# An attention and expert kernel: the first projection in contraction halves, its bias as a product of one row, its halves split straight from PSUM, and group 1 normalised by two engines

**Profile.** How to read it: one execution, slowest core, us unless ns; L and a number is a source line. 1 busy time by engine, 2 the same in 40 slices (tenths; PEclk the granted TensorE clock), 3 DMA queues, 4 the chain that set the end, 5 groups by cost and what they waited for, 6 DMA issues and landing times.

```text
span 1009.5 us, 26092 instructions
## 1 busy us (share of the span) xinstructions
PE 998.6 (99%) x9837; PEld 698.9 (69%) x9837; DVE 902.2 (89%) x1547; ACT 783.5 (78%) x924; POOL 92.6 (9%) x99
## 2 busy tenths in 40 slices
PE   8999999999999999999999999999999999999997
PEld 5666677777777777777777776675677777777775
DVE  8898899899899899999999989778888898898898
ACT  5886788988998998898898884548677667668662
POOL 2322000000000000000000000017400000000001
PEclk9999999999999999999999999999999999999999
DMA  8221000100110010020020024154100000000001
GB/s 302 87 43 41 1 2 0 45 19 0 42 21 0 21 42 0 0 63 0 0 63 0 0 60 149 37 172 155 56 2 21 21 0 21 21 0 21 0 22 42
DMA packets 57037, 40.15 MB, mean 40 GB/s; under 512 B 32096, under 2 KB 55456, under 8 KB 56608
## 3 DMA queue, kind: packets, MB, share of 16 engines
q1 hardware_dynamic: 56096, 39.31, 12.8%
q10 hardware_dynamic: 896, 0.30, 0.1%
HBM read 24.88 MB, written 7.37 MB: 32 GB/s over the span
## 4 chain that ended last, share of the span: by engine, by line
PE 94%; DVE 4%; issue 1%; ACT 0%; DMA 0%; POOL 0%; POOLq 0%; DVEq 0%
PE sc L663 31%; PE sc L940 16%; PE acc L799 8%; PE acc L801 7%; PE acc L800 7%; PE acc L999 4%; PE acc L1001 4%; PE acc L1000 4%; PE acc L675 2%; PE acc L677 2%; PE acc L679 2%; PE sc L652 2%; PE sc L695 1%; PE acc L958 1%; PE acc L960 1%; PE acc L961 1%
## 5 line engine op out<-in xcount | busy, mean ns | idle before, releaser
L1442 DVE TENSOR_TENSOR zbuf<-sc,lw 128x1024 f32<-128x1024 f32 x128 | 156.4, 1222 | 43.2 <-PE sc L663 37.4
L1106 ACT ACTIVATE zbuf<-zbuf 128x1024 f32<-128x1024 f32 x128 | 134.8, 1053 | 75.2 <-DVE zbuf L1442 74.9
L663 PE MATMUL sc<-xtTl,xnTh 128*128 (+1 forms) x480 | 142.8, 379 | 0.0
L663 PE MATMUL sc<-xtTh,xnTh 128*128 (+1 forms) x480 | 142.8, 379 | 0.0
L663 PE MATMUL sc<-xtTh,xnTl 128*128 (+1 forms) x480 | 142.7, 379 | 0.0
L940 PE MATMUL sc<-xtTh,vmat 128*128 (+1 forms) x504 | 139.5, 379 | 0.0
L1114 ACT ACTIVATE ebuf<-zbuf 128x1024 f32<-128x1024 f32 x128 | 135.3, 1057 | 4.0
L1505 DVE SCALAR_TENSOR_TENSOR phl<-ebuf,zbuf 128x1024 f16<-128x1024 f32 x96 | 116.8, 1216 | 0.2
L799 PE MATMUL acc<-vmat,phl 128*128 (+1 forms) x576 | 116.9, 221 | 0.0
L800 PE MATMUL acc<-vmat,phl 128*128 (+1 forms) x576 | 116.5, 219 | 0.0
L801 PE MATMUL acc<-vmat,phl 128*128 (+1 forms) x576 | 116.3, 220 | 0.0
(11 more groups left out here) (310 smaller groups left out, 2829.8 us busy)
## 6 DMA issues: line engine op xcount, KB each, us to landing
xres<-in_L_attn_x_dram SPq DMA_DIRECT2D x8, 512.0 KB, 7.2
xn_f<-in_L_attn_x_dram SPq DMA_DIRECT2D x14, 256.0 KB, 3.0
lw<-in_L_ffn_w_dram SPq DMA_DIRECT2D x14, 256.0 KB, 5.2
out_dram<-xres SPq DMA_DIRECT2D x7, 512.0 KB, 2.9
x1keep<-xn_f SPq DMA_DIRECT2D x6, 512.0 KB, 2.6
xres<-x1keep SPq DMA_DIRECT2D x12, 256.0 KB, 5.1
xnTh<-in_L_ffn_w_dram SPq DMA_DIRECT2D x8, 256.0 KB, 4.4
xnTl<-in_L_ffn_w_dram SPq DMA_DIRECT2D x8, 256.0 KB, 6.3
```

The lines of the kernel that those rows point to most:

```text
L663: mm = pe.matmul(sc[:, u, s, :], tr(jm, h, k, (2 * u + s) * P, P), tr(im, b, k, 0, IB), start=(i == 0 and k == 0), stop=(i == 2 and k == K ...
L1106: act.activation(zbuf[:, u], zbuf[:, u], ACT.Tanh).then_inc(tanh_ok, 1)
L1442: ve.tensor_tensor(zbuf[:, u].rearrange("p (s c) -> p s c", s=2), sc[:, u], lwpair(b, jp), ALU.mult).then_inc(z_ok, 1)
```

**Starting point.**

- time, median of 3 runs: 1011.11 us (1011.09 to 1011.44)
- the profiled execution's own time: 1011.29 us
- its span in the trace: 1009.5 us
- TensorE busy (matmul): 998.6 us, 99%
- VectorE busy: 902.2 us, 89%
- ScalarE busy: 783.5 us, 78%
- GpSimd busy: 92.6 us, 9%
- chain that ended last, TensorE's share: 94%

**Task.**

```python
x = L0_attn_x                                   # (1, 4096, 256)
xn = layernorm(x)
x_tran = xn @ W + b                             # W (256, 256)
w = exp(tanh((x_tran @ xn.T) * lw))             # lw[i,j] = 1/(|i-j| + 1e-7), 0 on the diagonal
w = w * (1 - eye); w = w / (w.sum(-1) + 1e-7)
x = x + layernorm(w @ xn)
x = x + layernorm(ffn(layernorm(x)))            # mean over tokens -> top 2 of 8 experts, gelu
```

**Change tried.** The first projection runs in the order contraction half 0, then 1, each product waiting only for the piece that it needs; the copy of the transposed high half is made in two pieces. Its bias is put into PSUM first, by a product in float32 of a row of b with a row of the constant 16 (the scale of W), between the first and the last part of a shorter warm-up (32 and 8 transposes instead of 64). ScalarE writes the high half of the first projection straight from PSUM, and VectorE the low half, in place of a biased float32 tile, two casts and two subtractions. Of group 1's four tiles ScalarE normalises two and VectorE two. The other groups' projections are as before, their counts shifted.

```diff
+            def first_bias():
+                pe.wait_ge(row_one, 1)
+                pe.wait_ge(row_in, 16)
+                for m in range(KD):
+                    pe.matmul(sc[:, 1, m, :], brow[:, m * P:(m + 1) * P], scale_row, start=True, stop=False,
+                              skip_group_check=True)
+            def first_xt_product():
+                pe.wait_ge(w_hi, 1)
+                for m in range(KD):
+                    for n, (wp, xp, k) in enumerate(((Wh, xnTh, 0), (Wl, xnTh, 0), (Wh, xnTh, 1), (Wl, xnTh, 1), (Wh, xnTl, 0), (Wh, xnTl, 1))):
+                        if m == 0 and n == 0:
+                            pe.wait_ge(tp_first, 1)
+                        if m == 0 and n == 1:
+                            pe.wait_ge(w_lo, 1)
+                        if m == 0 and n == 2:
+                            pe.wait_ge(tp_hi, 1)
+                        if m == 0 and n == 4:
+                            pe.wait_ge(tp_lo, 1)
+                        mm = pe.matmul(sc[:, 1, m, :], wp[:, k, m * P:(m + 1) * P], tr(xp, 0, k, 0, IB),
+                                       start=False, stop=(n == 5), skip_group_check=True)
+                    mm.then_inc(xt_ok, 1)
...
-            warm_up(WARM, 1)
+            warm_up(WARM // 2, 0)
+            first_bias()
+            warm_up(WARM // 8, 0)
...
-            pe.wait_ge(w_hi, 1)
-            pe.wait_ge(w_lo, 1)
-            xt_product(0)
+            first_xt_product()
...
         @block.scalar
+            act.dma_start(brow, b_d.rearrange("(a n) -> a n", a=1)).then_inc(row_in, 16)
...
+            def first_high():
+                for m in range(KD):
+                    act.wait_ge(xt_ok, m + 1)
+                    act.activation(backward(xtTh, m), sc[:, 1, m, :], ACT.Copy, scale=1.0 / WSCALE).then_inc(first_hi, 1)
...
-            act.activation(xnTh[:, 0:BLK], tdst(0, 0), ACT.Copy).then_inc(tp_hi, 1)
-            act.wait_ge(small_in, 48)
-            xt_bias(0)
-            x_norm(1)
+            act.activation(xnTh[:, 0:IB], tdst(0, 0)[:, 0:IB], ACT.Copy).then_inc(tp_first, 1)
+            act.activation(xnTh[:, IB:BLK], tdst(0, 0)[:, IB:BLK], ACT.Copy).then_inc(tp_hi, 1)
+            first_high()
+            x_norm(1, range(HP))
             v_hi(1, 1)
...
         @block.vector
+            ve.memset(scale_row, WSCALE).then_inc(row_one, 1)
...
-            def xt_half(g, m):
-                ve.wait_ge(xtf_ok, KD * g + m + 1)
-                ve.tensor_copy(tr(xtTh, g, m, 0, IB), xtf[:, m * IB:(m + 1) * IB]).then_inc(xt_hi, 1)
-                xt_low(g, m)
+            def first_low(m):
+                ve.wait_ge(first_hi, m + 1)
+                ve.scalar_tensor_tensor(out=backward(xtTl, m), in0=sc[:, 1, m, :], scalar=1.0 / WSCALE, in1=backward(xtTh, m),
+                                        op0=ALU.mult, op1=ALU.subtract).then_inc(first_lo, 1)
...
             x_stats(1, 1)
-            xt_half(0, 0)
+            first_low(0)
+            first_low(1)
             x_shift(1)
-            xt_half(0, 1)
+            for t in range(HP, TB):
+                ins = ve.tensor_scalar(xtile(1)(t), xtile(1)(t), mv[:, 1, t, 0:1],
+                                       rstd[:, 1, t:t + 1], ALU.subtract, ALU.mult)
+            ins.then_inc(xn_two, 1)
```

More of the change, by code:

```diff
@@ L138, in program @@
         hbias = sb("hbias", [P, TB])
+        brow = ebuf[0:1, 1, 0:D]
+        scale_row = ebuf[0:1, 0, 0:IB]
         Wf = zbuf[:, 0, 0:KD * D].rearrange("p (k n) -> p k n", k=KD)
@@ L244, in program @@
         tp_hi = sem("tp_hi")
+        tp_first = sem("tp_first")
+        row_in = sem("row_in")
+        row_one = sem("row_one")
+        first_hi = sem("first_hi")
+        first_lo = sem("first_lo")
+        xn_two = sem("xn_two")
         tp_lo = sem("tp_lo")
@@ L318, in tr, with backward @@
             return buf[:, bass.ds(g * BLK + k * IB + c, n)]
+        def backward(buf, m):
+            return bass.AP(buf, m * IB + IB - 1, [[NB * BLK, P], [-1, IB]])
         def tdst(g, part):
@@ L724, in block0_step @@
                 pv(0, 2 * g - 2, 0, start=first, fresh=first)
-                pe.wait_ge(xtf_ok, KD * (g + 1))
+                pe.wait_ge(xtf_ok, KD * g)
                 scores(0, g, 1, wait_z=False)
@@ L753, in first_scores @@
                 return mm
-            pe.wait_ge(xt_hi, 1)
+            pe.wait_ge(first_hi, 1)
             first_scores(0, xnTh, xtTh, start=True)
             first_scores(0, xnTl, xtTh)
-            pe.wait_ge(xt_lo, 1)
+            pe.wait_ge(first_lo, 1)
             first_scores(0, xnTh, xtTl)
-            pe.wait_ge(xt_hi, KD)
+            pe.wait_ge(first_hi, KD)
             first_scores(1, xnTh, xtTh)
             first_scores(1, xnTl, xtTh)
-            pe.wait_ge(xt_lo, KD)
+            pe.wait_ge(first_lo, KD)
             first_scores(1, xnTh, xtTl, stop=True).then_inc(scores_ok, 1)
-            pe.wait_ge(xtf_ok, KD)
             for s in range(2):
@@ L777, in _ @@
             pv(0, NP - 3, 1)
-            pe.wait_ge(xt_hi, KD * NB)
-            pe.wait_ge(xt_lo, KD * NB)
+            pe.wait_ge(xt_hi, KD * (NB - 1))
+            pe.wait_ge(xt_lo, KD * (NB - 1))
             for u in range(2):
@@ L1063, in v_hi @@
                 act.wait_ge(xn_ok, g + 1)
+                if g == 1:
+                    act.wait_ge(xn_two, 1)
                 act.activation(vblock(g, 0, D), xblock(g), ACT.Copy).then_inc(vh_ok, 1)
@@ L1073, in xt_bias @@
             def xt_bias(g):
-                if g > 0:
-                    act.wait_ge(xt_lo, KD * g)
+                if g > 1:
+                    act.wait_ge(xt_lo, KD * (g - 1))
                 for m in range(KD):
@@ L1084, in xt_high, with x_norm @@
                 for m in range(KD):
-                    act.wait_ge(xtf_ok, KD * g + m + 1)
+                    act.wait_ge(xtf_ok, KD * (g - 1) + m + 1)
                     act.activation(tr(xtTh, g, m, 0, IB), xtf[:, m * IB:(m + 1) * IB], ACT.Copy).then_inc(xt_hi, 1)
-            def x_norm(g):
+            def first_high():
+                for m in range(KD):
+                    act.wait_ge(xt_ok, m + 1)
+                    act.activation(backward(xtTh, m), sc[:, 1, m, :], ACT.Copy, scale=1.0 / WSCALE).then_inc(first_hi, 1)
+            def x_norm(g, ts=range(TB)):
                 act.wait_ge(shift_ok, max(g - 1, 1))
-                for t in range(TB):
+                for t in ts:
                     ins = act.activation(xres[:, TB * g + t, :], xres[:, TB * g + t, :], ACT.Identity,
@@ L1162, in _ @@
             softexp(1, 1, fresh=True)
+            act.wait_ge(small_in, 48)
             xt_bias(1)
@@ L1208, in step @@
                     if b == 1:
-                        act.wait_ge(xt_lo, KD * NB)
+                        act.wait_ge(xt_lo, KD * (NB - 1))
                     (drain if b - 1 < MB else drain_mixed)(b - 1)
@@ L1426, in xt_low @@
             def xt_low(g, m):
-                ve.wait_ge(xt_hi, KD * g + m + 1)
+                ve.wait_ge(xt_hi, KD * (g - 1) + m + 1)
                 ve.tensor_tensor(tr(xtTl, g, m, 0, IB), xtf[:, m * IB:(m + 1) * IB], tr(xtTh, g, m, 0, IB),
                                  ALU.subtract).then_inc(xt_lo, 1)
-            def xt_half(g, m):
-                ve.wait_ge(xtf_ok, KD * g + m + 1)
-                ve.tensor_copy(tr(xtTh, g, m, 0, IB), xtf[:, m * IB:(m + 1) * IB]).then_inc(xt_hi, 1)
-                xt_low(g, m)
+            def first_low(m):
+                ve.wait_ge(first_hi, m + 1)
+                ve.scalar_tensor_tensor(out=backward(xtTl, m), in0=sc[:, 1, m, :], scalar=1.0 / WSCALE, in1=backward(xtTh, m),
+                                        op0=ALU.mult, op1=ALU.subtract).then_inc(first_lo, 1)
             def weigh(b, jp, u):
```

**Predicted.** The kernel was to gain only what block 0's second step gains on TensorE: scores 0.6 us earlier, mostly given back at VectorE's weighing, 0.15 us remaining, perhaps 0.1 more. Forecast 1010.9 us, range 1010.2 to 1012.1.

**Outcome.** New time over old: 1.0019, so close to no change.

The changed kernel takes 1013.25 us (median of 21 runs, 1011.43 to 1015.41), the kernel before 1011.14 us (median of 21). The ratio is 1.0019, 95% interval [1.0013, 1.0025]: slower by 2.1 us, beyond the upper end of the forecast range. The profiled execution took 1013.31 us, with a span of 1011.5 us against 1009.5 us.

What follows compares the result with a forecast made beforehand.

Steps and rivals of the forecast that it cites:

- the second step of block 0: TensorE's row at 19.61 us; the kernel was to end earlier only by as much as this starts earlier.
- the strongest way to the other side: Warm-up: the two products take longer or leave TensorE slow, first transposes 1 to 3 us late, kernel 1013 us.
- under 1.1 us each they fit: Warm-up: two float32 products of 512 columns fit the 2.2 us freed by dropping 24 of 64 transposes.
- TensorE's scores 0.6 us earlier: Block 0: first scores start at about 12.8 instead of 13.26 us, run without gaps, end some 0.6 us earlier.
- the first weighing on VectorE: VectorE's first weighing of scores, at 16.27 us before, was to move by only 0.1 to 0.2 us.
- 0.15 us would remain: Gain left after most of TensorE's 0.6 us is given back at the weighing; perhaps 0.1 more at first value product.
- The sum: VectorE's work before the first weighing: 0.84 us of casts removed against 0.69 us of normalised tiles added.

**Why the prediction was wrong.**

**The main cause.** The changed kernel puts two bias products of a single row into the warm-up (the transposes of an identity that TensorE runs ahead of its first real work) in place of 24 of its 64 transposes. In the execution traced, TensorE then stays at 1.2 GHz until 13.5 to 13.8 us, where it had risen to 2.4 GHz between 6.5 and 7 us. The products themselves take 3.7 us at the low rate, so the first transposes start at 10.27 instead of 7.98 us, and the transposes and the first four of the twelve projection products behind them run at half the rate. First scores, first weighing and the second step are all late by 2.1 to 2.2 us, and the kernel ends 2.1 us later. With products of the same type, passes and columns but of all 128 rows in their place, the kernel took 1010.41 us instead of 1013.25; with eight float16 products of one row it took 1014.21 us. So it is neither float32 nor the number of passes. What is left is the single row, or the constant row that is streamed with it in both slow kinds; these two were not varied apart. Neither of the two kernels used for this comparison computes the bias, and one is fast and the other slow, so its absence is not the cause either.

**What the prediction had right.** It said that the kernel can end earlier or later only by as much as the second step of block 0 moves on TensorE. The step moved by 2.12 us, the end by 2.1 us; and in all six kernels that were traced beside the one before, from 0.6 us earlier to 2.6 us later at that step, the execution's own time moved with it to within 0.3 us. It named as the strongest way to the other side that the two products take longer, or leave TensorE slow, with 1013 us; that is what happened, at 1013.25 us. It held this unlikely: it gave slower by over 0.2% a chance of 0.06, and put 1012.1 us as the upper end.

**The step that failed.** The prediction gave the two products the 2.2 us that 24 transposes had taken, "under 1.1 us each they fit", with no row for such a product, and took for granted that TensorE's rate would rise as before. Each took 1.9 us, because the rate did not rise. At the high rate they would have fitted: where they came behind 48 transposes, both together took 1.98 us. The length alone did no harm: the products of all rows took 2.9 us, 0.7 us more than the 2.2 us, and that kernel took 1010.41 us. The sign was in the profile of before: 64 transposes in 5.82 us is 0.091 us each, and the traces have 0.106 us at the low and 0.056 us at the high rate, so the rate rose only late among them, and the warm-up was still doing its work when the products were to replace part of it.

**The shorter warm-up has a share.** With the products left out and nothing in their place, the kernel took 1012.01 us, with runs from 1010.31 to 1013.46 us; with the 64 transposes back, 1010.44 us. So of the 2.8 us between this and the changed kernel some 1.6 us came with the 24 missing transposes alone, and 1.2 us more with the products of one row in their place. The transposes were not idle filling: until the rate has risen, what stands in for them must raise it as they do.

**A size that was off.** For the rest of the change the prediction had TensorE's scores 0.6 us earlier and the first weighing on VectorE only 0.1 to 0.2 us earlier, so that 0.15 us would remain. Without the bias products and with the full warm-up, the weighing came at 15.63 instead of 16.27 us, and the kernel took 1010.44 instead of 1011.15 us, 0.7 us less. The sum had set 0.84 us of casts against 0.69 us of normalising and left out two waits of VectorE itself in the kernel before, which the reordering also removes: 0.27 us for the scores, and 0.17 us for GpSimd's part of the normalising:

```profile
14.11 0.16 DVE L1423 SCALAR_TENSOR_TENSOR shift<-mv,rstd 128x4 f32<-128x4 f32 x1 [0.17 <-POOL rstd L547]
```

With them the sum is 0.84 - 0.69 + 0.17 + 0.27 = 0.59 us, against 0.64 measured. The rest of the change was worth about 0.7 us; the products of one row and the shorter warm-up together then cost 1013.25 - 1010.44 = 2.8 us.

**The spread.** The changed kernel's runs lie between 1011.43 and 1015.41 us, those with products of all rows between 1010.22 and 1010.79 us. The executions traced differ in when the rate rises (between 10.2 and 11.6 us with 40 transposes and no products, 13.5 to 13.8 us in the changed kernel, 13.9 to 14.7 us with float16 products), and their own times follow it (1011.17, 1013.31 and 1014.18 us). They are not the only kind. The mean granted clock is 0.999 or 1.000 in nine of the changed kernel's 21 runs, the traced one among them (1013.08 to 1014.18 us). In the other twelve it is 0.996 to 0.998: six took 1011.43 to 1012.12 us, three 1013.15 to 1013.27 us, three 1015.12 to 1015.41 us. It was 0.998 too in the traced execution with the products behind 48 transposes, where the rate had risen before the products and fell again between 10 and 11 us. So in those twelve the rate probably rose earlier than in the traced one and fell once or more; none of them was traced, and this stays open.

The Trainium skill (TensorE: Matmul & The Clock Gate, "What's actually happening") says that the warm-up is a budget of time and not of a number of matmuls, and that whatever is issued first runs at the lower rate. The kernel before agrees: its rate rose within the 64 transposes, between 6.5 and 7 us. The changed kernel does not: in the execution traced TensorE was busy without a gap from 2.23 us to 13.5 us and was still at 1.2 GHz. There it also counted which matmuls it was given.

**What to carry to other kernels.**

Work that is put into a warm-up in place of the warming instructions has to raise the clock as they did; time it by the spacing of equal matmuls in front of it and behind it, not by whether TensorE is busy. Products of one row are best kept away from a place where the rise of the rate depends on them. Products of all rows did no harm there (1010.41 us), but they were of an identity; the bias itself as a product of all rows was not run. When the work of one engine is summed against its work before, its waits go into the sum too.

**What was not expected of the hardware.**

- TensorE was busy for 11 us and stayed at 1.2 GHz, when 3.7 us of it were products of a single row (two in float32, or eight in float16); float32 products of 128 rows at the same place let it rise within them. The rows streamed differed too, a constant against an identity.
- A fall came soon after such products in the one execution traced with the rate already risen: after 1.98 us of them the granted clock went from 1.00 to 0.50 between 10 and 11 us and stayed there to beyond 13 us, with TensorE idle for only 0.33 us in between. That they caused it is not shown.
- A float32 product of 512 columns showed as two passes, together 1.9 us at the low rate (3.78 us for four passes) and about 1 us at the high one (1.98 us for four).
- In these traces the granted clock reads 1.00 ahead of the first rise, while equal instructions are spaced for 1.2 GHz.
